# A new slot schedule for the attention pipeline, and expert weights converted to bf16 in DRAM ahead of their load

**Profiler page.** How to read it: one execution, slowest core, us unless ns; L and a number is a source line. 1 busy time by engine, 2 the same in 40 slices (tenths; PEclk the granted TensorE clock), 3 DMA queues, 4 the chain that set the end, 5 groups by cost and what they waited for, 6 DMA issues and landing times.

```text
span 1090.0 us, 14485 instructions; the slowest of 8 cores (1075.1 to 1090.0 us)
## 1 busy us (share of the span) xinstructions
PE 916.9 (84%) x4610; PEld 432.2 (40%) x4610; DVE 477.6 (44%) x804; ACT 417.2 (38%) x707; POOL 126.2 (12%) x185
## 2 busy tenths in 40 slices
PE   1647678779878978989965798989999999999998
PEld 0123233334334434444412565634444444444443
DVE  3747968975996764214301244414510321112100
ACT  3344375588555465653000576724300231013200
POOL 4200000000000000111470000035500000000000
PEclk9977889899989989999977799999999999999999
DMA  9992011252249528999998633499941797137010
GB/s 180 202 174 48 1 40 59 78 170 97 78 122 173 166 79 193 196 210 218 219 191 250 145 119 115 115 209 203 217 128 56 182 194 185 58 101 131 1 58 39
DMA packets 55305, 147.15 MB, mean 135 GB/s; under 512 B 6592, under 2 KB 32704, under 8 KB 48576
## 3 DMA queue, kind: packets, MB, share of 16 engines
q0 software_dynamic: 24656, 72.38, 38.3%
q1 hardware_dynamic: 28848, 73.72, 20.4%
q10 hardware_dynamic: 1728, 0.14, 0.1%
HBM read 171.65 MB, written 41.42 MB: 195 GB/s over the span
## 4 chain that ended last, share of the span: by engine, by line
PE 56%; DMA 15%; issue 9%; DVE 9%; ACT 6%; POOL 3%; ACTq 1%; SPq 0%; DVEq 0%; POOLq 0%
PE pbank L590 16%; PE pbank L628 15%; DMA xsr<-xs_d 4%; PE pbank L532 3%; PE pbank L500 3%; POOL xs_d L1570 3%; PE pbank L675 3%; PE pbank L658 3%; PE pbank L620 3%; DMA xt<-x 2%; DMA xs_d<-latm,p2i 2%; PE pbank L486 2%; PE pbank L561 2%; PE pbank L472 2%; DMA lat_d<-latb 2%
## 5 line engine op out<-in xcount | busy, mean ns | idle before, releaser
L628 PE MATMUL pbank<-dn,upq 128*128 128x512 bf16 x1024 | 231.8, 383 | 11.6 <-issue 10.7
L590 PE MATMUL pbank<-y2f,upb 128*128 128x512 bf16 x1024 | 227.1, 383 | 4.9 <-ACT upq L1392 4.9
L1392 ACT ACTIVATE upq<-pbank 128x512 bf16<-128x512 f32 x128 | 75.5, 597 | 241.1 <-PE pbank L590 228.3
L628 PEld LDWEIGHTS pbank<-dn,upq 128*128 128x128 bf16 x1024 | 100.0, 98 | 139.1 <-issue 21.7
L590 PEld LDWEIGHTS pbank<-y2f,upb 128*128 128x128 bf16 x1024 | 100.4, 99 | 126.1 <-issue 10.1
L971 DVE TENSOR_TENSOR upq<-upq 128x512 bf16<-128x512 bf16 x128 | 52.0, 425 | 137.5 <-ACT upq L1392 133.8
L1110 DVE TENSOR_TENSOR x1b<-x1b,pbank 128x512 f32<-128x512 f32 x32 | 21.7, 687 | 162.5 <-PE pbank L628 152.6
L877 DVE TENSOR_TENSOR_SCAN yab<-ekv,c_sab,adec 128x512 f32<-128x512 bf16 x64 | 78.2, 1263 | 24.6 <-ACT inv L1324 24.6
L459 PE MATMUL pbank<-c_identb,nrm 128*128 128x128 bf16 x256 | 25.7, 260 | 57.5 <-ACT nrm L1273 27.8
L472 PE MATMUL pbank<-xk,wk 128*128 128x512 bf16 x256 | 68.8, 414 | 6.1 <-DVE xk L841 6.1
L500 PE MATMUL pbank<-xv,wv 128*128 128x512 bf16 x256 | 71.8, 428 | 1.7 <-DVE xv L841 1.7
(11 more groups left out here) (163 smaller groups left out, 1052.7 us busy)
## 6 DMA issues: line engine op xcount, KB each, us to landing
upb<-upT POOLq DMA_DIRECT2D x32, 1024.0 KB
xres<-x SPq DMA_DIRECT2D x18, 512.0 KB, 5.9
x_d<-xres SPq DMA_DIRECT2D x16, 512.0 KB, 7.3
dn<-downT POOLq DMA_DIRECT2D x8, 1024.0 KB, 19.9
x1b<-x_d SPq DMA_DIRECT2D x16, 512.0 KB
out<-x1b SPq DMA_DIRECT2D x16, 512.0 KB, 2.6
xt<-x SPq DMA_DIRECT2D x14, 512.0 KB, 4.8
xs_d<-zeros SPq DMA_DIRECT2D x8, 736.0 KB, 7.3
```

Source lines behind the costliest of these rows:

```text
L590: last = pe.matmul(pb[n % 4][:], upb[gi % 4][:, c, ts(l, 128)], y2f[:, c, :], start=(c == 0), stop=(c == NCH - 1))
L628: last = pe.matmul(pb[4 + m % 4][:], upq[:, ds, ts(T % 4, 128)], dn[ds // 4][:, ds % 4, ts(h)], start=(kind == "x2" and ds == 0), stop=(ds ...
L1392: s.activation(upq[:, n % 32, :], pb[n % 4][:], AF.Relu).then_inc(a_up, 1)
```

**Old kernel.**

- time, median of 3: 1096.17 us (1086.82 to 1096.66)
- the profiled execution: 1091.71 us, its slowest core's span 1090.0 us
- spans of the 8 cores: 1075.1 to 1090.0 us
- busy on the slowest core: PE 916.9 us (84%), DVE 477.6 (44%), ACT 417.2 (38%), POOL 126.2 (12%)
- mean granted TensorE clock: 0.941 on that core

**Computes.**

```python
def attn(x):                                   # x is layernormed, [2048, 1024]
    shifted = concat([0, x[:-1]])
    xk, xv, xr = (x * tm + shifted * (1 - tm) for tm in (tmk, tmv, tmr))
    k, v, r = xk @ Wk.T, xv @ Wv.T, sigmoid(xr @ Wr.T)
    wkv = scan over tokens, per channel:       # aa, bb, pp: running sums and max
        p = max(pp, u + kk); out = (e^(pp-p) aa + e^(u+kk-p) vv) / (e^(pp-p) bb + e^(u+kk-p))
        p2 = max(w + pp, kk); aa, bb, pp = ...
    return (r * wkv) @ Wo.T

def ffn(x):                                    # x is layernormed, [2048, 1024]
    scores = sigmoid(x @ gate.T)               # 8 experts, 2 groups of 4, top 2 of one group
    lat = x @ fc1.T                            # latent 512
    for e in range(8):                         # tokens sorted by expert
        he = relu2(xs @ w1[e].T) @ w2[e].T     # w1[e], w2[e]: 512 x 512, float32 inputs
    routed = scatter_add(he * score) @ fc2.T
    shared = relu2(x @ up.T) @ down.T          # 1024 -> 4096 -> 1024
    return routed + shared

x = x + attn(layernorm(x));  x = x + ffn(layernorm(x))
```

**Modification.** The attention's side work is placed by tables (`SLOTS`, `SLOTS1`), one entry for each step and tile, instead of by conditions in the loops; the order of statistics (`sums`) is now apart from that of the norm buffers. In a slot TensorE now does r, Wo, transposes, v, the differences (diff_r, then neg_r), transposes, fc1, and then k of the next slot. VectorE's mixes for the next block go from slots e = 3 to 6 to slots 5, 6 and 7 (two of the four steps in slot 7) and stand between run_max and the scans, and num_den comes behind out_mul and the residual. ScalarE does norms and bank-5 copies between er_exp and dec_exp. The fc1 product of a block moves one slot ahead, into e = 7 of the block behind it. Two more x tiles are asked for ahead of the loop.

Sixteen DMAs on GpSimd's queue, one behind each norm statistic of slots 4 to about 22, copy w1T[i] and w2T[i] from float32 to bf16 tensors in DRAM. The loads of w1a and w2a stay where they are in the queue and read those tensors, so they convert nothing.

```diff
+    w1_b = nc.dram_tensor("w1_b", [NE, 128, 4, 512], BF16).ap()
+    w2_b = nc.dram_tensor("w2_b", [NE, 128, 4, 512], BF16).ap()
...
+    SLOTS = {"stats": ((-4, -3, 0, 1), (2, 3, 4, 6)),
+             "norm": ((-2, -1, 2, 3), (4, 5, 6, 7)),
+             "tr": ((-1, 1, 3, 4), (5, 6, 6, 7)),
+             "cm": ((-1, 1, 3, 4), (5, 6, 7, 7))}
+
+    SLOTS1 = {"stats": (-1, -1, 0, 1), "norm": (-1, 0, 2, 3),
+              "tr": (0, 2, 3, 4), "cm": (1, 2, 3, 4)}
+
+    def slot_of(step, k, T):
+        if k == 0 and T // 4 == 1:
+            return SLOTS1[step][T % 4]
+        return SLOTS[step][k][T % 4] + 8 * (T // 4 + (1 if k else -1))
+
+    def tiles(step, k, g):
+
+        return [T for T in range(0 if k else 4, NT)
+                if slot_of(step, k, T) == g]
...
         def diff_r(g):
 
             pe.wait_ge(a_er, g + 1)
+            pe.wait_ge(v_R, g + 1)
...
                 r_mm(g)
-                neg_r(g)
+                if t >= 1 and 2 <= e <= 5:
+                    wo_mm(4 * (t - 1) + e - 2)
+                for T in tiles("tr", 0, g):
+                    if T % 4:
+                        transposes(0, T)
+                if t >= 2 and e == 0:
+                    gate_mm(t - 2)
                 v_mm(g)
                 diff_r(g)
-                if t + 1 < TBN and 1 <= e <= 3:
-                    transposes(0, 4 * (t + 1) + e)
+                neg_r(g)
+                for T in tiles("tr", 1, g):
+                    transposes(1, T)
+                for T in tiles("tr", 0, g):
+                    if T % 4 == 0:
+                        transposes(0, T)
+                if t >= 1 and e == 7:
+                    for i in range(4):
+                        fc1_mm(t - 1, i)
                 if g + 1 < NG:
                     k_mm(g + 1)
-                if t >= 1 and 2 <= e <= 5:
-                    wo_mm(4 * (t - 1) + e - 2)
-                if t + 1 < TBN and e == 0:
-                    transposes(0, 4 * (t + 1))
-                if t >= 2 and e < 2:
-                    fc1_mm(t - 2, 2 * e)
-                    fc1_mm(t - 2, 2 * e + 1)
-                if t >= 2 and e == 0:
-                    gate_mm(t - 2)
-                if t >= 1 and e >= 4:
-                    transposes(1, 4 * (t - 1) + e - 4)
...
             if g < NG:
                 run_max(g)
+                if t + 1 < TBN and e >= 5:
+                    for j in (0,) if e == 5 else (1,) if e == 6 else (2, 3):
+                        diff_x(t + 1, j)
+                        for m in range(3):
+                            mix(t + 1, j, m)
+                    if e == 7 and t + 2 < TBN:
+                        carry(t + 1)
             if g >= 1 and g - 1 < NG:
                 scans(g - 1)
-                num_den(g - 1)
             if g >= 2:
                 out_mul(g - 2)
...
+            if g < NG and t >= 1 and 2 <= e <= 5:
+                residual(4 * (t - 1) + e - 2)
+            if g >= 1 and g - 1 < NG:
+                num_den(g - 1)
             if g < NG:
-                if t + 1 < TBN and 3 <= e <= 6:
-                    diff_x(t + 1, e - 3)
-                    for m in range(3):
-                        mix(t + 1, e - 3, m)
-                    if e == 6 and t + 2 < TBN:
-                        carry(t + 1)
                 mul_v(g)
-                if t >= 1 and 2 <= e <= 5:
-                    residual(4 * (t - 1) + e - 2)
...
             er_exp(g)
+            for T in tiles("norm", 1, g):
+                ln_norm(1, T)
+            for T in tiles("cm", 1, g):
+                to_cm(1, T)
+            for T in tiles("norm", 0, g):
+                ln_norm(0, T)
+            if t >= 1 and e == 7:
+                lat_out(t - 1, (0, 1))
+            if t >= 2 and e == 0:
+                lat_out(t - 2, (2, 3))
+            for T in tiles("cm", 0, g):
+                to_cm(0, T)
+            dec_exp(g)
             ek_exp(g)
-            dec_exp(g)
-            if t >= 2 and e == 0:
-                to_cm(1, 4 * (t - 2) + 3)
-            if t + 1 < TBN and e <= 3:
-                T = 4 * (t + 1) + e
-                to_cm(0, T)
-                if e < 3:
-                    ln_norm(0, T + 1)
-            if t >= 1:
-                if e >= 5:
-                    to_cm(1, 4 * (t - 1) + e - 5)
-                if e >= 4:
-                    ln_norm(1, 4 * (t - 1) + e - 4)
-            if t + 2 < TBN and e == 7:
-                ln_norm(0, 4 * (t + 2))
+            for T in tiles("stats", 0, g):
+                ln_stats(0, T)
+            for T in tiles("stats", 1, g):
+                ln_stats(1, T)
             if g >= 1:
                 inv_den(g - 1)
...
-        for n, (k, T) in enumerate(ring[4:]):
+        for n, (k, T) in enumerate(sums[4:]):
...
             ln_var(k, T)
+            if 4 <= n < 20:
+
+                i = (n - 4) // 2
+                if n % 2:
+                    g.dma_start(out=w2_b[i], in_=w2T[i]
+                                ).then_inc(d_cv["w2"], 16)
+                else:
+                    g.dma_start(out=w1_b[i], in_=w1T[i]
+                                ).then_inc(d_cv["w1"], 16)
...
-        g.dma_start(out=w1a[:], in_=w1T.rearrange("e p l i -> p e (l i)")
+        g.wait_ge(d_cv["w1"], 16 * NE)
+        g.dma_start(out=w1a[:], in_=w1_b.rearrange("e p l i -> p e (l i)")
                     ).then_inc(d_w1, 16)
...
-        g.dma_start(out=w2a[:], in_=w2T.rearrange("e p i l -> p e (i l)")
+        g.wait_ge(d_cv["w2"], 16 * NE)
+        g.dma_start(out=w2a[:], in_=w2_b.rearrange("e p i l -> p e (i l)")
                     ).then_inc(d_w2, 16)
```

More of the change, by code:

```diff
@@ L230, in build_program @@
     t_lat, a_lat = sem("t_lat"), sem("a_lat")
-    d_rc, d_zero = sem("d_rc"), sem("d_zero")
+    d_rc, d_zero, d_cv = sem("d_rc"), sem("d_zero"), {
+        n: sem("d_cv_" + n) for n in ("w1", "w2")}
     d_y2, d_dn, d_fc2 = sem("d_y2"), sem("d_dn"), sem("d_fc2")
@@ L255, in build_program @@
     NT = 4 * TBN
-    ring = [(0, T) for T in range(5)]
-    bank5 = [(0, T) for T in range(4)]
[L261 to L273, removed]
-            if t >= 1:
[L275 to L280, removed]
-            bank5.append((2, t - 2))
-            bank5 += [(1, 4 * (t - 1) + i) for i in range(4)]
-            bank5.append((2, t - 1))
+    SLOTS = {"stats": ((-4, -3, 0, 1), (2, 3, 4, 6)),
+             "norm": ((-2, -1, 2, 3), (4, 5, 6, 7)),
+             "tr": ((-1, 1, 3, 4), (5, 6, 6, 7)),
+             "cm": ((-1, 1, 3, 4), (5, 6, 7, 7))}
@@ new lines, in build_program @@
+    SLOTS1 = {"stats": (-1, -1, 0, 1), "norm": (-1, 0, 2, 3),
[7 more added lines that the diff above has]
+                if slot_of(step, k, T) == g]
+    sums = [(0, T) for T in range(4)]
+    ring = [(0, T) for T in range(4)]
@@ new lines, in build_program @@
+    bank5 = [(0, T) for T in range(4)]
+    for g in range(-1, NG):
+        t, e = g // NCH, g % NCH
+        ring += [(1, T) for T in tiles("norm", 1, g)]
+        ring += [(0, T) for T in tiles("norm", 0, g)]
+        sums += [(0, T) for T in tiles("stats", 0, g)]
+        sums += [(1, T) for T in tiles("stats", 1, g)]
+        bank5 += [(0, T) for T in tiles("tr", 0, g) if T % 4]
+        if t >= 2 and e == 0:
+            bank5.append((2, t - 2))
+        bank5 += [(1, T) for T in tiles("tr", 1, g)]
+        bank5 += [(0, T) for T in tiles("tr", 0, g) if T % 4 == 0]
@@ L284, in build_program @@
+    sums += [(1, T) for T in range(NT - 4, NT)]
+    ring += [(1, T) for T in range(NT - 4, NT)]
+    bank5.append((2, TBN - 2))
+    bank5 += [(1, T) for T in range(NT - 4, NT)]
+    bank5.append((2, TBN - 1))
     place = {kt: n for n, kt in enumerate(ring)}
     place5 = {kt: n for n, kt in enumerate(bank5)}
-    assert len(ring) == 2 * NT and len(bank5) == 2 * NT + TBN
+    assert len(ring) == len(sums) == 2 * NT and len(bank5) == 2 * NT + TBN
     def x_tile(T):
@@ L345, in sync_program @@
             load_xres(T)
+        load_xt(6)
+        load_xt(7)
         for t in range(TBN + 1):
[L347 to L350, removed]
             if t >= 2:
                 store_lat(t - 2)
-            if t >= 1:
-                for i in range(4):
+            for i in range(4):
+                if t >= 1:
                     T = 4 * (t - 1) + i
@@ L363, in sync_program @@
                                      in_=zeros).then_inc(d_zero, 16)
+                if i < 2 and 4 * t + 8 + i < NT:
+                    load_xt(4 * t + 8 + i)
+            for i in range(2):
+                if 4 * t + 10 + i < NT:
+                    load_xt(4 * t + 10 + i)
+            if t >= 1:
                 store_y2(t - 1)
@@ L704, in tensor_program @@
                 r_mm(g)
-                neg_r(g)
+                if t >= 1 and 2 <= e <= 5:
[5 more added lines that the diff above has]
+                    gate_mm(t - 2)
                 v_mm(g)
                 diff_r(g)
-                if t + 1 < TBN and 1 <= e <= 3:
-                    transposes(0, 4 * (t + 1) + e)
```

(65 more changed lines are left out.)

**Estimate beforehand.** It took chains between engines to bound the attention's slots (DVE alone where mixes and residual meet), and the last scatter, queued behind weight loads, the tail. 1096 - 25 (attention) - 20 (tail) = 1051 us, 8 in 10 between 1030 and 1075.

**Effect.** Run time went down by 3.5%.

The changed kernel takes 1055.8 us (median of 4, 1053.4 to 1069.8) against 1096.4 us before. The ratio is 0.9645 with a 95% interval of 0.9545 to 0.9745: 3.6% faster, 40.6 us. The spans of its eight cores run from 1025.5 to 1055.4 us.

| | before | after |
|---|---|---|
| first up product on TensorE (end of the attention), mean of the cores | 408.8 us | 384.1 us |
| experts' first transposes, cores 0 to 3 | 588.4 to 600.9 | 553.2 to 561.6 |
| experts' first transposes, cores 4 and 5 | 598.6, 587.1 | 534.5, 535.3 |
| from there to the end of the core's span, mean | 489 | 491 |

A forecast was written before the change was run, and what follows sets the result against it.

The forecast's parts named there:

- 25 us, half of the idle time of PE, from 141 us on: Attention, 141 to 417 us: the stretch can shrink by at most about 50 us; half taken, since slot 7 will be long.
- the way to the other side: Attention: conversions hold up the x tiles and take back more than both gains, 1110 us; slower by over 1% given 0.02.
- Nothing between 81 and 141 us: Attention, 81 to 141 us: no gain taken, as DVE is already busy 52 of 60 us.
- w2a lands near 550 us, the last scatter in 5 us: Tail: plain loads take about half the DMA time; w2a lands ahead of the last scatter, which lands in perhaps 5, not 25.7 us.
- 20 us saved, all on the path: Tail: the last scatter's faster landing shortens the whole time by 20 us.
- The conversions should be hidden: Attention: the 16 conversions fall where the DMA engines are busy 39% or less, so should add no time.
- The other way named to the other side: Attention, ScalarE: norms before the decay exponential delay next slot's r 1 to 2 us in 32 slots; 1110 us, slower chance 0.02.

**Why the time came out near the prediction, and where its parts did not.**

The prediction was 1051 us, from 25 us saved in the attention and 20 us behind it, with a range of 1030 to 1075; 1055.8 us was measured, 40.6 us less than before. That the sum came so near is in part luck, since errors cancelled in both terms. Of the attention's 24.7 us only some 14 came in the stretch that the term was worked out for; the other 11 came ahead of it, nearly all in a part that had no term. The 20 us behind the attention were 12 us on cores 0 to 3 and 31 on cores 4 and 5. From the slowest core of before to the slowest of after (spans of 1090.0 and 1055.4 us) the attention gave 28.5 us, the way from there to the experts 8.5 us, and the rest took 2.4 us more.

Below, a slot is one of the 32 steps of the attention, eight to each of its blocks 0 to 3, and means leave out cores 6 and 7 of the changed kernel, which had a lower granted clock in its profiled execution.

**The main cause** is the new slot schedule. Alone it takes the kernel from 1095.0 to 1063.0 us (ratio 0.9712, 0.9664 to 0.9761), 32 of the 40.6 us. In the changed kernel the attention ends at 384.1 us instead of 408.8. The order of ScalarE's norms and copies, now placed in the time in which ScalarE would wait for v and the differences, is a part without which the gain is gone: with ScalarE's old order put back into the changed kernel the attention ended 33 us later, at 416.7 us, and the kernel was only 0.8% faster than before (ratio 0.9919, 0.9842 to 0.9996). It is not enough by itself: put alone into the old kernel it gained nothing (408.6 us, ratio 1.0001). The rest of the schedule (TensorE's and VectorE's orders, the place of the mixes and of fc1) was never run without the conversions and the new ScalarE order, nor taken apart.

**"25 us, half of the idle time of PE, from 141 us on":** this term was too large. That stretch was blocks 1 to 3 of the kernel before. They took 275.0 us to the first up product before and 261.2 after, in the mean of the cores, 13.8 us less; on the slowest cores PE's idle time in them fell from 50 to 39 us. The prediction put the lost half down to slot 7 of a block, with its two mixes. That slot did grow, from 8 us to between 17 and 20, but a further 19 us were lost in slots 13 to 15, in block 1: 19 to 23 us each, where their like in block 2 take 13, 12 and 19. There ScalarE waited 21.3 us for x tiles 12 and 13 on the slowest core, whose loads stood in SyncE's queue behind a reload that waits for the second norm, and behind a zero fill. With these two loads ahead of the stores the block took 83.2 instead of 101.9 us, blocks 1 to 3 took 249.2 us, 25.8 less than before, and the kernel 1043.6 us (ratio 0.9533). So half of the idle time was there to be had, but behind a wait that the prediction did not have in its sum. It named held-up x tiles as the way to the other side and laid them to the conversions; the wait was there without conversions too, 14 us in the mean instead of 19.

**"Nothing between 81 and 141 us":** this held, and what it left out is what came before. On the slowest core of before that stretch is block 0 from the end of its slot 2. Its slots 3 to 7 took 55.1 us before and 53.9 after: slots 3 and 4, now free of mixes, fell from 12 to 7 us each, and slot 7 took the gain back. But block 0 as a whole went from 90.3 to 79.7 us, nearly all of it in its slots 1 and 2, which took 24.0 us before and 14.2 after. They lie ahead of 81 us, where the prediction had no term at all. On the two slowest cores of before slot 2 alone took 23 us, as ScalarE waited 12 us in it for an x tile, and 10 to 15 us on the others. That load waits for a norm to free its buffer, and the changed kernel does this norm a slot sooner; that this is why the wait is shorter is argued from the order and was not run by itself.

**"w2a lands near 550 us, the last scatter in 5 us":** the mechanism held. The plain load of w2a landed in 41.8 us (core 4) instead of 68.2, a ratio of 0.61 where the prediction took about one half, and the last scatter 3.1 us behind its issue instead of 25.7. With the schedule alone, and so with converting loads, it took 27.4 us again. The Trainium skill says in DMA: Bandwidth & Descriptors, section "Two DMAs through the same engine are not ordered", that descriptors in one queue of one engine start in order; the trace is in line with it, as the scatter's 27.4 us with the converting loads ahead of it show.

**"20 us saved, all on the path":** this step missed, in different ways on the two halves of the chip. On cores 0 to 3 the way from the end of the attention to the experts fell only from 184.5 us to 172, because of the first down products. These are 55 to 57 us long elsewhere and took 78 to 84 us there: in a patch of 23 to 30 us TensorE issued one matmul every 1.5 to 3.6 us, with no wait that the trace shows, and the products became the last thing before the experts. The slowest core was one of these. On cores 4 and 5, without the patch, the way fell from 183 us to 152, more than predicted: 24 us from the scatter's landing, and 7 us because the last scatter was issued 147 us behind the end of the attention instead of 154. With the schedule alone that was 148 us, so the 7 us are the schedule's. Without the scatters all eight cores did the down products in 55 to 57 us and the experts started at 525 to 535 us. The prediction had read the scatter's landing as the end of the path and had not asked what came next: in the kernel before the patch was on cores 4 to 7, and their down products ended only 0.6 to 10 us ahead of that landing (at 586 us, 10 us ahead, on the slowest core), against 25 us and more on the other four. For the time as a whole the conversions are worth some 7 us here, 1063.0 against 1055.8, by ratios of 0.9712 and 0.9645 whose intervals overlap.

**"The conversions should be hidden":** nearly true of the new schedule, where the attention ends 3.6 us later with them than without. It rested on the DMA engines being busy 39% in the mean, and that was a poor ground: the same conversions in the old schedule cost 23 us of attention and made the kernel slower, 1118.2 us (ratio 1.0206, 1.0146 to 1.0266). The store of one x1 tile then landed in 24.1 us on one core (13.9 to 24.7 on the eight), where it took 6.5 to 8.3 before, and a reload, then an x tile, waited behind it in an in-order queue. The new order of SyncE's queue asks for x tiles 8 to 11 before any store and for the last two before the store of y2, which probably keeps them out of that line; it was not tried apart. That route to the other side (1110 us) was thus real in size; that the new order of SyncE's queue is what closed it is not shown. The Trainium skill says in DMA: Bandwidth & Descriptors, section "Queues, rings and completion order", that each DMA engine takes turns between the queues that have work; the slow store, issued by SyncE while GpSimd's queue converted, fits that, though no run here separates the turns from the zero fill in the same queue.

**The other way named to the other side**, that norms ahead of the decay exponential hold up r of the next slot, cost less than the order gave in the new schedule: without it the attention ended 33 us later. In the old one it was there: TensorE then waited 15.6 us for the decay exponential on one core, and the attention gained nothing.

**What to carry to other kernels.**

A mean DMA share says nothing about a transfer that an in-order queue stands behind: look in the chain of waits for stores whose landing gates a reload, and put the loads that do not wait for them ahead. When a wait is taken off the path, price on every core what ends second before the gain is counted whole; here it ended 0.6 to 10 us earlier on half of the cores of the kernel before, and it took the place. Fill an engine's waits only together with the order of its partners: the ScalarE order worth 33 us in one schedule was worth nothing in the other. And compare stretches that hold the same work, not the same times in the span: read at fixed times the attention's gain seemed to lie from 141 us on, and two fifths of it lay before 81.

**What the runs showed of the hardware that was not expected.**

In every run with the scatters the first down products slowed on the four cores of exactly one die: mostly one matmul each 1.4 to 4 us, over 21 to 40 us, with "issue" as the only reason. On these cores, four in each of seven profiled executions, it began 13 to 24 us behind the first scatter and ended 4 to 14 us behind the last one's issue. That cost 18 to 42 us over the 55.5 us of the undisturbed cores (73 to 97 us in all). In the kernel before it was hidden, since the scatter's landing came later still. It went away on all cores in the one run with the scatters left out.

The clock did not start it. On core 1 of the changed kernel the patch began at 506 us, after TensorE had been busy without a gap from 480. The granted clock was 1.00 up to 509 us and 0.50 behind it, the lower level of 1.2 GHz (PE, PEld, DVE, ACT, POOL busy, clock, DMA share, GB/s):

```profile
505.00:509.00 4.00, 2.02 (x8) 0.58 (x6) 0.00 (x0) 0.00 (x0) 2.96 (x4) 1.00 1.02 345
509.00:517.00 8.00, 1.77 (x3) 0.41 (x4) 0.00 (x0) 0.00 (x0) 6.38 (x7) 0.50 1.00 366
```

From 517 to 541 us it was 0.53 there, and 0.86 on core 4, without the patch. Nor is it the loading of instructions: from 505 to 537 us the instruction queues of core 1 moved no packet. Why one die alone is hit, and what TensorE lacks there, stays open: no run here tells it.
